# Loading tables in earlier stages of a two-layer gated attention and expert kernel: router tables with x, the second attention's context split in the first, and GpSimd's share of a normalization

### What does this kernel compute?

```python
x = x + tanh(g_xattn[0]) * L0_xattn(ctx, ctx, layernorm(x))   # feature map exp(z), exp(-z); 16 heads; softmax over 77 keys
x = x + tanh(g_ffn[0])   * L0_ffn(layernorm(x))               # router + gelu actor choose k of 8 SwiGLU experts, I = 336
x = x + tanh(g_xattn[1]) * L1_xattn(layernorm(x), ctx, ctx)   # softmax attention with relative key and value tables
x = x + tanh(g_ffn[1])   * L1_ffn(layernorm(x))               # top 2 of 8 experts, relu squared, H = 256
```

### What does the change do?

- The tables of both routers are cleared, filled and loaded in the block that loads x, behind x on SyncE's queue. r0 and r1 no longer load or clear them. ScalarE runs a dummy Tanh at the start of r0.
- In the routers GpSimd normalizes one of four sequences of a group in place of two or three, and there are four buffers of normalized x in place of two.
- In a0 the 20 loads of the experts' weights are issued by SyncE in its slot 2, behind the context of sequence 2, in place of ScalarE ahead of slot 0. They land in one staging tile, and the split is three GpSimd instructions in a slot in place of nine.
- In a0 GpSimd also writes the float16 parts of each sequence's context for a1, and SyncE waits for that before it overwrites the buffer.
- a1's six tables are loaded in e0 and split at the start of f0 (high parts on ScalarE, low parts on GpSimd). The block `split_a1` is gone.

```diff
 # load_x
+                sp.wait_ge(cleared, sum(len(r.zeros) for r in routers))
+                for r in routers:
+                    for t, src in r.loads:
+                        sp.dma_start(t, src).then_inc(r.loaded, 16)
 # feature_attention, SyncE
                     if inside(n, 0, B):
                         wait(sp, z_ready, n - 1)
+                        wait(sp, ctx_split, n - 1)
                         sp.dma_start(xc[p][:, P:P + KC], io["ctx"][:, n, :]).then_inc(ctx_in[p], 16)
+                    if isinstance(n, int) and n == 2:
+                        for dst, src in stage_cuts:
+                            sp.dma_start(dst, src).then_inc(stage_in, 16)
 # feature_attention, ScalarE
-                for arrived, cuts in zip(stage_in, stage_cuts):
-                    for dst, src in cuts:
-                        act.dma_start(dst, src).then_inc(arrived, 16)
                 act.wait_ge(weights_ready, 6)
 # feature_attention, GpSimd
+                def high_context(n, p):
+                    if inside(n, 0, B):
+                        pool.wait_ge(ctx_in[p], (n - p) * 8 + 16)
+                        nc.gpsimd.tensor_copy(ctx_t[0][:, n, :], xc[p][:, P:P + KC]).then_inc(ctx_high, 1)
+                def low_context(n, p):
+                    if inside(n, 0, B):
+                        pool.wait_ge(ctx_high, n + 1)
+                        nc.gpsimd.tensor_tensor(ctx_t[1][:, n, :], xc[p][:, P:P + KC], ctx_t[0][:, n, :],
+                                                ALU.subtract).then_inc(ctx_split, 1)
                 def slot(n, p):
                     low_prob(n - 1)
                     mask_keys(n + 1, 1 - p)
+                    high_context(n + 1, 1 - p)
+                    low_context(n + 1, 1 - p)
                     if not isinstance(n, int):
                         split_weights(n - LO)
                     add_bias(n)
                 def split_weights(g):
-                    for k, (t32, high, low) in enumerate(split):
-                        pool.wait_ge(stage_in[k], 16 * len(stage_cuts[k]))
...
+                    t32, high, low = (t[:, g, :] for t in split)
+                    pool.wait_ge(stage_in, 16 * len(stage_cuts))
+                    nc.gpsimd.tensor_tensor(t32, t32, wscale[:, :].broadcast_to(list(t32.shape)),
+                                            ALU.mult).then_inc(piece_scaled, 1)
+                    pool.wait_ge(piece_scaled, g + 1)
+                    nc.gpsimd.tensor_copy(high, t32).then_inc(piece_high, 1)
+                    pool.wait_ge(piece_high, g + 1)
+                    nc.gpsimd.tensor_tensor(low, t32, high, ALU.subtract)
 # stacked_router (xn[g % 2] becomes xn[g % XN] everywhere)
-    S, TURN, XT = G // stack, 4, 2 * stack
+    S, TURN, XT, XN = G // stack, 4, 2 * stack, 4
-            return (0, 1) if g % 2 == 0 else (0, 1, 2)
+            return (0,)
-                sp.wait_ge(cleared, 4 if actor else 1)
-                for t, src in loads:
-                    sp.dma_start(t, src).then_inc(loaded, 16)
-                        wait(pool, turned, g - 1)
+                        wait(pool, turned, g + 1 - XN)
-                        wait(dve, turned, g - 1)
+                        wait(dve, turned, g + 1 - XN)
-                if actor:
-                    act.wait_ge(cleared, 4)
-                act.wait_ge(loaded, 16 * len(loads))
+                act.wait_ge(loaded, 16 * len(loads))
+                if actor:
+                    nc.scalar.activation(warm[:, :], half[:, 0:1], ACT.Tanh)
 # expert_scores, SyncE
+                for t, src in loads:
+                    sp.dma_start(t[:, :, :], src).then_inc(loads_in, 16)
 # scored_experts, ScalarE and GpSimd, each ahead of its groups
+                act.wait_ge(staged_in, 16 * len(staged))
+                for t32, (t_high, _) in zip(staged, tables):
+                    nc.scalar.activation(t_high[:, :, :], t32[:, :, :], ACT.Copy).then_inc(tables_high, 1)
+                for k, (t32, (t_high, t_low)) in enumerate(zip(staged, tables)):
+                    pool.wait_ge(tables_high, k + 1)
+                    nc.gpsimd.tensor_tensor(t_low[:, :, :], t32[:, :, :], t_high[:, :, :], ALU.subtract)
 # relative_attention
-        split_float16(nc, "split_a1", [(io["ctx"][:, own, :], ctx_t[0][:, own, :], ctx_t[1][:, own, :], 1.0)
-                                       for own in quarters] +
...
+        w_q, w_rows, w_k, w_v, key_table, value_table = tables
```

More of the change, by code:

```diff
@@ L1 @@
 from contextlib import ExitStack
+from functools import partial
 import concourse.bass as bass
@@ L124, in _, with load_x @@
                                                         op0=ALU.mult, op1=ALU.mult))
-def load_x(nc, B, x, x_all, stats):
+def load_x(nc, B, x, x_all, stats, routers):
     G = 4
@@ L131, in load_x @@
         loaded = [ctx.enter_context(nc.semaphore(f"x_loaded{g}")) for g in range(G)]
+        cleared, filled = (ctx.enter_context(nc.semaphore(n)) for n in ("routers_cleared", "routers_filled"))
         with nc.Block(name="load") as block:
@@ L137, in _ @@
                     sp.dma_start(x_all[:, own, :], x[:, own, :]).then_inc(loaded[g], 16)
+                sp.wait_ge(cleared, sum(len(r.zeros) for r in routers))
+                for r in routers:
+                    for t, src in r.loads:
+                        sp.dma_start(t, src).then_inc(r.loaded, 16)
+            @block.gpsimd
+            def _(pool):
+                for r in routers:
+                    for t in r.zeros:
+                        nc.gpsimd.memset(t[:, :], 0.0).then_inc(cleared, 1)
             @block.vector
             def _(dve):
+                gelu = routers[0]
+                nc.vector.memset(gelu.tanh_scale[:, :], GELU_CUBE * (2.0 / 3.141592653589793) ** 0.5).then_inc(filled, 1)
+                nc.vector.memset(gelu.half[:, :], 0.5).then_inc(filled, 1)
+                dve.wait_ge(filled, 2)
+                for own in gelu.router_rows:
+                    nc.vector.memset(gelu.tanh_scale[own, :], 0.0)
+                    nc.vector.memset(gelu.half[own, :], 1.0)
                 for g in range(G):
@@ L144, in _, with feature_attention @@
                         nc.vector.bn_stats(stats[:, n, :], x_all[:, n, :])
-def feature_attention(nc, B, io, x_all, stats, mean, rstd, xn_shift, ident, gates, weights):
+def feature_attention(nc, B, io, x_all, stats, mean, rstd, xn_shift, ident, gates, ctx_t, weights):
     with ExitStack() as ctx:
@@ L184, in feature_attention @@
         rden = [sb(f"rden{p}", [P, NH]) for p in range(2)]
[L186 to L190, removed]
+        w_high, w_low, w_cuts = weights
+        stage = sb("stage", list(w_high.shape))
+        stage_in, stage_cuts = sem("stage_in"), [c for cut in w_cuts for c in cut(stage)]
+        split = [t[:, :].rearrange("p (g w) -> p g w", g=B - 8) for t in (stage, w_high, w_low)]
         piece_scaled, piece_high = sem("piece_scaled"), sem("piece_high")
@@ L199, in feature_attention @@
         weights_in, ctx_in = sem("weights_in"), [sem(f"ctx_in{p}") for p in range(2)]
-        weights_ready = sem("weights_ready")
+        weights_ready, ctx_high, ctx_split = sem("weights_ready"), sem("ctx_high"), sem("ctx_split")
         xn_ready, xn_t, xn_copied = sem("xn_ready"), sem("xn_t"), sem("xn_copied")
@@ L557, in feature_attention, with inner_columns, inner_rows @@
         nc.all_engine_barrier()
[L560 to L585, removed]
 def whole(t, src):
     return [(t[:, :, :], src)]
-def inner_columns(t, src):
+def inner_columns(src, at, t):
     by_expert = src[:, 0, :].rearrange("p (e i) -> p e i", e=NE)
-    cuts, to = [], 0
+    cuts, to = [], at
     for lo, hi in ((0, 2 * P), (2 * P, 2 * P + HALF), (2 * P + HALF, I0)):
         n = NE * (hi - lo)
-        cuts.append((t[:, 0, to:to + n].rearrange("p (e i) -> p e i", e=NE), by_expert[:, :, lo:hi]))
+        cuts.append((t[:, to:to + n].rearrange("p (e i) -> p e i", e=NE), by_expert[:, :, lo:hi]))
         to += n
     return cuts
-def inner_rows(t, src):
+def inner_rows(src, at, t):
     s = src.rearrange("r (e c) d -> r e c d", c=C0)
+    t = t[:, at:at + M0 * D].rearrange("p (m d) -> p m d", d=D)
     full = t[:, 0:FULL, :].rearrange("r (e k) d -> r e k d", k=2)
@@ L618, in inner_rows, with __init__, sb, stacked_router @@
     return cuts
-def stacked_router(nc, name, B, io, x_all, mean, rstd, ident, x_high, x_low, logits, stack, weights, actor=None):
+class RouterTables:
+    def __init__(self, nc, ctx, name, io, stack, actor):
+        def sb(n, s):
+            return ctx.enter_context(nc.sbuf_tensor(f"{name}_{n}", s, F32))
+        rows = P // stack
+        self.w_rows = sb("w_rows", [P, rows])
+        self.loaded = ctx.enter_context(nc.semaphore(f"{name}_loaded"))
+        if not actor:
+            self.zeros = [self.w_rows]
+            self.loads = [(self.w_rows[:, 0:NE], io[name + "_router"])]
+            return
+        out, first = MAX_K + NE, ROUTER_ROW
```

(86 more changed lines are left out.)

13 lines of the change are left out of this document (3 added, 10 removed).

### Where does the old version spend its time?

One profiled execution on the slowest core, in us unless ns is written; L12 is line 12 of the kernel. 1 busy time (PEld: TensorE's weight loads), 2 busy tenths in 40 slices (PEclk: granted clock), 3 DMA queues, 4 the chain that ended last, 5 costly groups with the idle time before them and its releaser, 6 DMA issues. The chain is left out here.

```text
span 2282.0 us, 82411 instructions
## 1 busy us (share of the span) xinstructions
PE 2088.5 (92%) x28022; PEld 1635.2 (72%) x28022; DVE 1928.7 (85%) x4317; ACT 1557.6 (68%) x3449; POOL 1646.8 (72%) x1771
## 2 busy tenths in 40 slices
PE   1999999964999999999994999999999964999999
PEld 0888888842666666666662899999999952666666
DVE  3999999956889888888885788888888857888888
ACT  1888888853555555555553677777777744888887
POOL 0677777652666666666663999999999944888887
PEclk9999999967999999999997999999999976999999
DMA  5000000002433232222312455555555530000000
GB/s 154 8 6 6 6 6 6 6 1 50 106 90 81 79 86 80 85 82 78 91 56 81 82 78 76 76 77 84 79 76 76 77 69 1 10 14 9 14 14 14
DMA packets 477162, 123.92 MB, mean 54 GB/s; under 512 B 432087, under 2 KB 447063, under 8 KB 476324
## 3 DMA queue, kind: packets, MB, share of 16 engines
q1 hardware_dynamic: 335556, 85.25, 18.0%
q10 hardware_dynamic: 141536, 37.76, 7.4%
HBM read 109.04 MB, written 13.89 MB: 54 GB/s over the span
## 5 line engine op out<-in xcount | busy, mean ns | idle before, releaser
L1158 POOL TENSOR_TENSOR f_low<-f_hidden,f_high 128x512 f16<-128x512 f32 x336 | 442.3, 1322 | 256.2 <-ACT f_high L1093 254.3
L1116 DVE TENSOR_TENSOR f_hidden<-f_hidden,f_share 128x512 f32<-128x512 f32 x336 | 372.8, 1110 | 0.0
L1302 POOL TENSOR_TENSOR f_low<-f_hidden,f_high 128x512 f16<-128x512 f32 x256 | 296.5, 1159 | 77.1 <-ACT f_high L1245 77.0
L1099 ACT ACTIVATE f_act_out<-f_gate 128x512 f32<-128x512 f32 x336 | 200.3, 596 | 193.7 <-PE f_gate L1063 193.7
L1139 DVE SCALAR_TENSOR_TENSOR f_hidden<-f_up,f_act_out 128x512 f32<-128x512 f32 x336 | 229.7, 684 | 83.9 <-PE f_up L1063 59.9
L1687 POOL TENSOR_TENSOR a_q_head_high<-a_q_t_high,a_head_mask 128x2048 f16<-128x2048 f16 x64 | 232.9, 3640 | 56.2 <-PE a_score L1489 48.2
L1093 ACT ACTIVATE f_high<-f_hidden 128x512 f16<-128x512 f32 x336 | 210.4, 626 | 74.1 <-DVE f_hidden L1116 72.5
L1073 PE MATMUL f_y<-w_down_high,f_high 128*128 128x128 f16 x1344 | 242.5, 219 | 2.2 <-POOL f_low L1158 2.2
L1073 PE MATMUL f_y<-w_down_high,f_low 128*128 128x128 f16 x1344 | 242.4, 219 | 0.0
L1073 PE MATMUL f_y<-w_down_low,f_high 128*128 128x128 f16 x1344 | 242.4, 219 | 0.0
L1687 POOL TENSOR_TENSOR a_q_head_low<-a_q_t_low,a_head_mask 128x2048 f16<-128x2048 f16 x64 | 232.8, 3638 | 0.0
(11 more groups left out here) (276 smaller groups left out, 8584.3 us busy)
## 6 DMA issues: line engine op xcount, KB each, us to landing
f_share<-expert_shares SPq DMA_DIRECT2D x128, 256.0 KB, 3.1
a_q_pos<-queries ACTq DMA_DIRECT2D x64, 512.0 KB, 4.2
f_share<-expert_shares SPq DMA_DIRECT2D x128, 128.0 KB, 3.0
relative_values<-a_rel_all SPq DMA_DIRECT2D x512, 8.0 KB, 1.7
x_all<-in_x SPq DMA_DIRECT2D x4, 1024.0 KB, 7.9
f_share<-expert_shares SPq DMA_DIRECT2D x128, 32.0 KB, 1.8
queries<-a_q_parts SPq DMA_DIRECT2D x64, 64.0 KB, 4.3
a_rel<-relative_values SPq DMA_DIRECT2D x64, 64.0 KB, 3.7
```

What stands on the lines that cost most here:

```text
L1099: nc.scalar.activation(act_out[m % RING][:, :], gate_ps[m % BANKS][:, :], ACT.Silu, scale=1.0 / WSCALE).then_inc(act_ready, 1)
L1116: nc.vector.tensor_tensor(hidden[r][:, :], hidden[r][:, :], share[k][:, :, :].rearrange("p t q -> p (t q)"), ALU.mult).then_inc(scaled, 1)
L1158: nc.gpsimd.tensor_tensor(low[r][:, :], hidden[r][:, :], high[r][:, :], ALU.subtract).then_inc(low_ready, 1)
L1302: nc.gpsimd.tensor_tensor(low[k][:, :], hidden[k][:, :], high[k][:, :], ALU.subtract).then_inc(low_ready, 1)
```

### How long did it take before?

| stretch, us | what runs | PE | DVE | ACT | POOL | clock |
|---|---|---|---|---|---|---|
| 0:57 | load, start of a0 | 8.72 | 20.04 | 8.63 | 3.69 | 1.00 |
| 171:228 | a0, steady | 57.00 | 55.17 | 50.74 | 42.98 | 1.00 |
| 440:480 | end of a0, start of r0 | 26.94 | 28.96 | 22.12 | 15.08 | 0.83 |
| 480:520 | r0 | 31.08 | 24.99 | 27.89 | 30.89 | 0.63 |
| 520:560 | end of r0, e0, start of f0 | 12.86 | 23.79 | 8.66 | 0.48 | 0.60 |
| 600:1140 | f0, steady | 540.00 | 478.01 | 322.03 | 361.11 | 1.00 |
| 1220:1260 | split_a1, start of a1 | 4.20 | 17.61 | 12.54 | 11.61 | 0.55 |
| 1260:1800 | a1, steady | 539.03 | 471.16 | 394.56 | 494.86 | 1.00 |
| 1840:1880 | end of a1, start of r1 | 20.83 | 20.26 | 14.74 | 13.88 | 0.70 |
| 1880:1920 | r1, start of e1 | 20.73 | 27.32 | 23.31 | 22.61 | 0.63 |

### What was predicted before the run?

The prediction took the long stages to be bound by TensorE and unchanged, with gains in the gaps between them. Its terms, 14 + 2 + 9 + 2 - 1 = 26 us, gave 2256 us, range 2245 to 2267.

### Did it help?

The edit saved 1.7% of the run time.

The kernel takes 2244.28 us after the change (median of four, 2243.82 to 2245.57), against 2282.56 us before: 38.3 us less, a ratio of 0.983 with a 95% interval of 0.9816 to 0.9845. The forecast was 2256 us with a range of 2245 to 2267, so the gain was larger than forecast and the time just outside the range.

What follows compares the result with a forecast made beforehand.

Steps and rivals of the forecast that it cites:

- the serial split: Between the barriers ahead of the second attention (a1): dropping the block split_a1, from 1225.7 to 1240.4 us, saves about 14 us.
- the first router: In r0: about 5 us less waiting for tables, 4 us more from VectorE's larger share of normalizing; 9 us together.
- the second router: In r1: GpSimd's 2.5 tiles a group at 0.80 us give way to VectorE's 2.1 us; only the start gains, 2 us.
- the start: Start of a0: first slot begins 12 us sooner, late context of sequence 3 stalls about 10 us; gain of 2 us.
- The table splits at the start of the first experts: In f0: splitting the tables delays ScalarE by 2.6 us, which three banks should hide; 0 to 1 us lost.
- The strongest way to slower: In a0: two context instructions on GpSimd lengthen 64 slots by 0.5 us, 32 us in all, for 2288 us; slower 0.03.

### Why the prediction fell short

The direction held, and the terms for the serial split and the first router came within 1 us; the time was missed mainly because one term, the second router's, was put at 2 us and measured 9.2 us. Of the 12 us by which the gain of 38.3 us exceeded the 26 us forecast, 7.2 lie there, 2.8 at the start and 0.8 in the first router; the remaining 1.5 us stand in the second attention (1.1) and outside the stages (0.4), and no run tells them from the spread.

The main cause of the outcome lies in the gaps between the long stages, and none of it is shown in the steady ones: the serial split ahead of the second attention is gone (14.1 us), and GpSimd no longer sets the length of the two routers (7.5 us of the second, 3.6 to 6.4 us of the first). Then come the first router's wait for its tables (about 4 to 5 us) and the start (4.8 us).

**The second router, 2 us forecast, 9.2 us measured: the step that failed.** The prediction set GpSimd's pace, 2.5 tiles a group at 0.80 us or 2.0 us a group, against VectorE's coming 2.1 us a group, and concluded that only the start gains. The second figure was right: 16 groups of 2.1 us are 33.6 us, and the stage took 32.6. The first was not the pace of the stage:

```profile
1901.15 2.64 POOL L702 TENSOR_SCALAR r_xn<-x_all,mean,rstd 128x128 f32<-128x128 f32 x3 [0.17 <-PE r_turn_ps L799]
...
1911.76 0.28 DVE L763 COPY logits<-r_out_ps 128x128 f32<-128x128 f32 x1
```

Before, the stage took 41.8 us. GpSimd's 40 tiles took 32.6 us, the last ended at 1903.8 us, 33.8 us into the stage, and 8.0 us of VectorE's and ScalarE's work came behind it, while VectorE had been idle for 17.5 us in the stage. The two figures compared do not cover the same work: GpSimd's 2.0 us a group are its normalizing alone, with that last stretch still to come, and VectorE's 2.1 us are all that it does in the stage. After the change the last normalization ends 23.9 us into the stage, and 8.7 us come behind it. With GpSimd's old share alone put back, its 40 tiles again took 32.6 us without a break, the second router 40.1 us and the kernel 2256.83 us, 12.6 us more; with two buffers of normalized x in place of four it took 34.0 us and the kernel 2245.19 us. So it is the share and not the deeper run-ahead. One normalization of 128x128 takes GpSimd 0.82 to 0.86 us on average in this stage, and VectorE 0.28 us when nothing disturbs it, as at the stage's start after the change (15 in 4.25 us):

```profile
1840.74 4.25 DVE L727 TENSOR_SCALAR r_xn<-x_all,mean,rstd 128x128 f32<-128x128 f32 x15 [0.55 <-PEq L90]
```

The Trainium skill, GPSIMD Engine Reference, section 4.1 Engine selection, gives elementwise work to VectorE and calls GpSimd about two times slower with two inputs and roughly at line rate with one. The trace agrees on the choice; on the rate it differs, and the measurement decides: this one-input instruction with two per-partition scalars takes about three times as long on GpSimd (0.83 against 0.28 us).

**The split ahead of the second attention, 14 us forecast, 14.1 us measured: the largest part of the outcome.** With the block put back alone the gap ahead of the second attention was 23.8 us in place of 9.7 and the kernel took 2255.39 us, 11.1 us more. Most of the difference between 14.1 and 11.1 us fits a cost that the prediction did not have: SyncE now waits for the context's parts before its third context load, so the weights behind it are issued 2.8 us later (37.99 in place of 35.15 us), and the first attention ended 2.7 us later than without that wait. The 11.1 us themselves are good to about 2 us.

**The start, 2 us forecast, 4.8 us measured.** The mechanism was right in both halves, and each was somewhat mis-sized. ScalarE starts 13.8 us sooner, not 12: the prediction had the constants ready near 33 us, and they were ready at 31.6. VectorE starts on them at 30.59 in place of 34.65 us without the weight loads beside them, and at 35.12 us with the loads issued by ScalarE again. The 22.4 us that it read as ScalarE's issuing are the engine's whole idle time; the first load was issued at 25.49 us and the last ended at 45.4, 19.9 us. The context of sequence 3, stuck behind 19.4 us of issuing on SyncE, holds the fourth sequence for 7.6 us, not 10. The prediction wanted that context 17 us after the first feature projection. From the first at 46.84 us, its third at 59.67 us and its slot of 6.4 us make 19. Before the change the first of ScalarE's issues and three of TensorE's feature projections are

```profile
25.49 3.39 ACTq L410 DMA_DIRECT2D a_stage<-in_gate_w  x3
...
46.84 1.73 PE L246 MATMUL a_prep<-a_xc,a_fm_w 128*128 128x205 f32 x4 [0.37 <-ACT a_xc L342]
...
59.67 0.86 PE L246 MATMUL a_prep<-a_xc,a_fm_w 128*128 128x205 f32 x4
...
65.73 0.86 PE L246 MATMUL a_prep<-a_xc,a_fm_w 128*128 128x205 f32 x4
```

so the fourth projection came 18.9 us after the first, and after the change it came 26.4 us after it (33.05 and 59.44 us), as forecast. About 1.5 us more go in the next slot, which takes 7.6 in place of 6.1 us at a lower clock. With the weights issued by ScalarE again the kernel took 2248.98 us, 4.7 us more, and the first attention ended at 471.7 in place of 466.8 us.

The Trainium skill, DMA: Bandwidth & Descriptors, section "Issuing engines are not separate DMA queues", says of the time a sequencer takes to initiate a DMA that it "is usually small relative to the DMA itself". For one load the trace agrees: about 1 us of issuing on average against 1.9 to 9.1 us from issue to landing. For the row of 20, 4.1 MB, it does not: issuing held ScalarE for 19.9 us before and SyncE for 19.4 us after, and the last load had landed 21.7 and 21.1 us after the first was issued, so what stood behind them in the same program waited for nearly the whole transfer.

**The first router, 9 us forecast, 9.8 us measured.** The forecast split it as 5 us for the tables and 4 us for the pace. Its own figures for the pace, 5.8 against 4.8 us on each of eight pairs, make 8 us, and it booked 4 without a reason, so the close sum is in part luck. With the tables' loads back in the routers the first transposes came 5.3 us later, the stage took 47.5 us and the kernel 2251.92 us; with GpSimd's old share alone the stage took 47.3 in place of 43.7 us. With the old share, two buffers and the late loads together the two routers took 53.0 and 41.6 us, nearly as before, and the kernel 2259.99 us. The size of each part is uncertain by 1 to 3 us, as the same code of this stage took 40.9 to 43.7 us.

**The table splits at the start of the first experts, 0 to 1 us forecast.** The stage was 1.1 us longer, 673.6 us, and not shorter again with the splits taken out of it (673.6 us), though its first SiLU then came 1.9 us sooner; in the other kernels with the same stage it took 672.2 to 674.2 us, so this term cannot be told from the spread.

**The strongest way to slower did not come.** It had the two context instructions lengthen each of 64 slots by 0.5 us. The slot stayed at 6.42 us with and without them; GpSimd was idle for 16 us of the 57 us from 171 to 228 us.

### What carries over to other kernels?

- When a stage's work moves from one engine to another, compare the stage's measured span with the whole work of the engine that will then be the busiest; the pace of the old engine alone leaves out what stands idle beside it and what comes behind its last piece.
- Moving a row of DMA issues off a critical engine moves the wait to whatever stands behind them in the new engine's program. Here 13.8 us were gained and some 9 us given back, as one small context load was issued behind 20 others; look for a slot in which the next load of that engine has slack longer than the issuing, or spread them. That was not tried here.
- A block that only prepares data between two barriers is worth nearly all of its span, if another stage has an engine with idle time in each slot: 14.1 us removed, about 2.7 us paid, and no slot longer.

### What did the runs show of the hardware?

A short stall was followed by a slower clock of TensorE, and by an amount that changed from run to run. The two rows show the 10 us behind the late context: the stretch, its length, the busy us of PE, PEld (TensorE's weight loads), DVE, ACT and POOL with their instructions, and then the granted clock, the DMA share and GB/s. After the change:

```profile
60.00:70.00 10.00, 10.00 (x111) 7.68 (x110) 7.02 (x18) 6.59 (x16) 3.22 (x6) 0.84 0.03 6
```

and in the run with GpSimd's old share, whose code is the same there:

```profile
60.00:70.00 10.00, 10.00 (x83) 7.71 (x83) 5.23 (x12) 4.51 (x11) 2.29 (x5) 0.53 0.02 5
```

In the second TensorE stays near its lower level of 1.2 GHz (0.53 of full speed) for most of the stretch and gets 83 instructions done in place of 111. From the late features to the next ones TensorE is busy throughout in every kernel, with 85 to 89 instructions, and the granted clock goes with the time that they take: 7.6 us at 0.87 after the change, 7.9 at 0.84 with the three router parts back, 8.0 at 0.83 with the split block back, 8.4 at 0.77 with two buffers and with the tables loaded in the routers, 9.9 at 0.60 with GpSimd's old share. Before the change, and with the weights issued by ScalarE, where nothing waits for that context, the same stretch took 6.1 us at 1.00. So the stall cost 1.5 to 3.8 us on top of itself, and 2.2 of the 2.7 us by which the first attention ended later with the old share stand there. The first router shows the same: the granted clock was 0.69, 0.79 and 0.83 in three runs of the same code, and the stage took 43.7, 41.5 and 40.9 us.
